# A perceiver layer on one core: the three quantised FFN weights are transposed inside the FFN instead of inside the self-attention

**Profiler page.** How to read it: one execution, slowest core, us unless ns; L and a number is a source line. 1 busy time by engine, 2 the same in 40 slices (tenths; PEclk the granted TensorE clock), 3 DMA queues, 4 the chain that set the end, 5 groups by cost and what they waited for, 6 DMA issues and landing times. The chain is left out here.

```text
span 1361.1 us, 21431 instructions
## 1 busy us (share of the span) xinstructions
PE 1265.4 (93%) x8447; PEld 1005.2 (74%) x8447; DVE 868.6 (64%) x1135; ACT 882.5 (65%) x1546; POOL 410.4 (30%) x370
## 2 busy tenths in 40 slices
PE   6999999999999999999999999999999979888663
PEld 5978787878787878697878787878788733657422
DVE  6467666666767676646676757675757645747266
ACT  7768677777777686767777777686858412525142
POOL 3515243343424251323333424251606022030000
PEclk9999999999999999999999999999999979997886
DMA  4000000000000012200000000000000064262000
GB/s 174 1 1 21 0 20 6 16 20 1 21 1 16 2 35 63 67 1 4 17 20 1 20 1 20 1 20 1 17 1 4 1 204 64 34 73 30 1 0 16
DMA packets 29683, 34.62 MB, mean 25 GB/s; under 512 B 3984, under 2 KB 26000, under 8 KB 29328
## 3 DMA queue, kind: packets, MB, share of 16 engines
q1 hardware_dynamic: 27536, 29.83, 8.4%
q0 software_dynamic: 2048, 3.43, 1.8%
HBM read 25.89 MB, written 0.52 MB: 19 GB/s over the span
## 5 line engine op out<-in xcount | busy, mean ns | idle before, releaser
L539 DVE TENSOR_TENSOR prob_sum<-prob_sum,probs 128x1024 f32<-128x1024 f32 x224 | 261.8, 1222 | 170.6 <-ACT probs L440 169.9
L346 POOL TENSOR_TENSOR k_split<-probs,k_split 64x512 fp32r<-64x512 f32 x128 | 164.7, 1287 | 358.3 <-ACT probs L402 356.8
L516 DVE TENSOR_REDUCE step_max<-scores_a 128x2 f32<-128x1024 f32 x128 | 156.6, 1224 | 90.3 <-PE scores_a L642 90.3
L348 POOL TENSOR_TENSOR k_split<-probs,k_split 64x512 fp32r<-64x512 f32 x128 | 164.7, 1286 | 9.6
L440 ACT ACTIVATE probs<-scores_a 128x1024 f32<-128x1024 f32 x98 | 100.6, 1026 | 93.2 <-PE scores_a L655 93.2
L516 DVE TENSOR_REDUCE step_max<-scores_b 128x2 f32<-128x1024 f32 x128 | 155.7, 1216 | 0.1
L440 ACT ACTIVATE probs<-scores_b 128x1024 f32<-128x1024 f32 x98 | 100.6, 1027 | 55.5 <-PE scores_b L655 55.5
L338 POOL TENSOR_TENSOR w_lo<-w_raw,w_hi 128x768 fp32r<-128x768 f32 x16 | 38.5, 2408 | 291.5 <-ACT w_hi L369 291.5
L666 PE MATMUL out_ps<-probs,v_near 128*64 128x256 f32 x1024 | 118.0, 382 | 0.0
L666 PE MATMUL out_ps<-probs,v_far 128*64 128x256 f32 x1024 | 118.0, 382 | 0.0
L654 PE MATMUL scores_a<-q_twice,k_split 128*128 128x256 f32 x392 | 100.4, 289 | 0.2 <-ACT probs L440 0.2
(11 more groups left out here) (228 smaller groups left out, 2871.0 us busy)
## 6 DMA issues: line engine op xcount, KB each, us to landing
ctx_rows<-in_ctx_dram SPq DMA_DIRECT2D x10, 512.0 KB, 3.9
w_raw<-in_L_xattn_w_v_dram SPq DMA_DIRECT2D x14, 256.0 KB, 3.2
probs<-in_ctx_dram SPq DMA_DIRECT2D x6, 512.0 KB, 6.7
grouped<-dots_sb SPq DMA_DIRECT2D x16, 136.0 KB
grouped<-dots_sb POOLq DMA_DIRECT2D x16, 136.0 KB, 13.1
w_raw<-in_L_xattn_w_q_dram SPq DMA_DIRECT2D x16, 128.0 KB, 2.2
w_raw<-in_L_xattn_w_k_dram SPq DMA_DIRECT2D x16, 128.0 KB, 2.3
wo_pair<-in_L_xattn_w_o_dram SPq DMA_DIRECT2D x16, 128.0 KB, 2.0
```

The costliest lines, as they stand in the source:

```text
L346: pool.tensor_tensor(k_split[DH:P, A, keys], staged[0:DH], k_split[0:DH, A, keys].bitcast(F32), ALU.subtract).then_inc(k_low, 1)
L348: pool.tensor_tensor(k_split[0:DH, B, keys], staged[DH:P], k_split[DH:P, B, keys].bitcast(F32), ALU.subtract).then_inc(k_low, 1)
L516: dve.tensor_reduce(step_max[:, :, 1 - h, j - 1], scores[h][:, :, :], X, ALU.max).then_inc(max_done, 1)
L539: dve.tensor_tensor(prob_sum[:, h, :], prob_sum[:, h, :], probs[:, j % 2, h, :], ALU.add).then_inc(sum_done, 1)
```

**Starting point.**

- time, median of 3: 1362.38 us (1362.26 to 1363.01)
- profiled execution: 1362.96 us, its span 1361.1 us
- PE busy over the span: 1265.4 us (93%)
- DVE / ACT / POOL busy: 868.6 / 882.5 / 410.4 us

**Task.**

```python
x = x + cross_attention(layernorm(x), ctx)          # untouched
x = x + self_attention(layernorm(x))                # talking heads, causal, 16 memory keys
x = x + ffn(layernorm(x), w_gate, w_up, w_down)

def ffn(x, w_gate, w_up, w_down):
    # W = lpbq_dequant(w): 4-bit values with one scale for each block of 32 inputs
    x = act_qdq(x)                                  # one scale for the whole tensor: max|x| / 32767
    up = act_qdq(x @ lpbq_dequant(w_up).T)
    gate = act_qdq(x @ lpbq_dequant(w_gate).T)
    sig = fixed_qdq_u16(sigmoid(gate))
    gate = act_qdq(gate * sig)
    o = act_qdq(gate * up)
    return o @ lpbq_dequant(w_down).T
```

**Modification.** The transposes and their copies are taken out of the self-attention. It now hands the quantised row-form weights (`hidden_w`, in a buffer that outlives it) to the FFN, whose own `ffn_wT` takes the transposed ones. In the FFN, PE's first instructions are the transposes of gate and up into banks 0 to 5, and ScalarE's first are the six copies. The down weight is transposed after the last up product, into banks 6 and 7.

```diff
 def self_attention(...):
...
-        wide = r.sbuf("wide", [P, 3 * FF * D // P])
-        hidden_w = [wide[:, n * FF * D // P:(n + 1) * FF * D // P] for n in (GATE, UP, DOWN)]
...
         def _(act):
...
-            def copy_weight(n, src):
-                act.wait_ge(hidden_made, n + 1)
-                copy(ffn_wT[:, n // WT_BANKS, n % WT_BANKS * 512:(n % WT_BANKS + 1) * 512], src
-                     ).then_inc(hidden_copied, 1)
-
-            for n in range(2 * WT_BANKS):
-                copy_weight(n, hidden_bank(n))
             for b in range(BATCH):
-                if b > 0:
-                    for n in range(2 * WT_BANKS, 3 * WT_BANKS):
-                        copy_weight(n, down_bank(n))
...
         def _(pe):
...
-            for m in (GATE, UP):
-                pe.wait_ge(hidden_chain, (m + 1) * W_OPS)
-                for k in range(4 * WT_BANKS):
-                    at = m * WT_BANKS + k // 4
-                    if k % 4 == 0 and at >= 4:
-                        pe.wait_ge(hidden_copied, at - 3)
-                    last = transpose_weight(pe, hidden_w[m], FC, k, hidden_bank(at)[:, k % 4 * P:(k % 4 + 1) * P], ident)
-                    if k % 4 == 3:
-                        last.then_inc(hidden_made, 1)
-            pe.wait_ge(hidden_copied, 2 * WT_BANKS)
             pe.wait_ge(wo_in, 16)
...
                 if b > 0:
                     pe.wait_ge(y_added, b * QT)
-                    pe.wait_ge(hidden_chain, 3 * W_OPS)
-                    for k in range(4 * WT_BANKS):
-                        out = down_bank(k // 4)[:, k % 4 * P:(k % 4 + 1) * P]
-                        last = transpose_weight(pe, hidden_w[DOWN], DC, k, out, ident)
-                        if k % 4 == 3:
-                            last.then_inc(hidden_made, 1)
...
-                    if n == first + RING - 1 and b > 0:
-                        pe.wait_ge(hidden_copied, 3 * WT_BANKS)
...
 def gated_ffn(...):
...
+        ffn_wT = r.sbuf("ffn_wT", [P, 3, FF * D // P])
...
+        def weight_bank(n):
+            return bank[n if n < 2 * WT_BANKS else 6 + n % 2]
...
         def _(act):
...
+            def copy_weight(n):
+                act.wait_ge(weight_made, n + 1)
+                act.activation(ffn_wT[:, n // WT_BANKS, n % WT_BANKS * 512:(n % WT_BANKS + 1) * 512],
+                               weight_bank(n)[:, :], ACT.Copy).then_inc(weight_copied, 1)
+
+            for n in range(2 * WT_BANKS):
+                copy_weight(n)
             act.wait_ge(moves_set, 2)
             act.activation(warm[:, 2:3], moves[:, 0:1], ACT.Sigmoid).then_inc(warmed, 1)
...
                 copy_hidden(FC + 3 + k, up[:, 3 + k, :])
+            for n in range(2 * WT_BANKS, 3 * WT_BANKS):
+                copy_weight(n)
             act.wait_ge(scaled, SCALED[UPS])
...
         def _(pe):
             mm = pe.matmul
+
+            def transpose_weights(n):
+
+                m, tiles = n // WT_BANKS, FC if n < 2 * WT_BANKS else DC
+                for k in range(4):
+                    last = transpose_weight(pe, hidden_w[m], tiles, n % WT_BANKS * 4 + k,
+                                            weight_bank(n)[:, k * P:(k + 1) * P], ident)
+                last.then_inc(weight_made, 1)
+
+            for n in range(2 * WT_BANKS):
+                transpose_weights(n)
             pe.wait_ge(norm_chain, NORMALISED)
...
             for n in range(2 * FC):
                 if n >= 6:
                     pe.wait_ge(hidden_copied, n - 5)
+                else:
+                    pe.wait_ge(weight_copied, max(WT_BANKS, n + 1))
...
+            for n in range(2 * WT_BANKS, 3 * WT_BANKS):
+                if n == 2 * WT_BANKS + 2:
+                    pe.wait_ge(weight_copied, n - 1)
+                transpose_weights(n)
             pe.wait_ge(hidden_copied, 2 * FC)
+            pe.wait_ge(weight_copied, 3 * WT_BANKS)
```

More of the change, by code:

```diff
@@ L840, in transpose_weight, with self_attention @@
     return pe.transpose(out, w[:, t * width + c * P:t * width + (c + 1) * P], ident[:, :])
-def self_attention(nc, w_q, w_kv, w_o, pre_proj, post_proj, mem_k, mem_v, w_gate, w_up, w_down, ffn_wT,
+def self_attention(nc, w_q, w_kv, w_o, pre_proj, post_proj, mem_k, mem_v, w_gate, w_up, w_down, hidden_w,
                    x_res, ident):
@@ L907, in self_attention @@
         hidden_chain = r.sem("hidden_chain")
-        hidden_made = r.sem("hidden_made2")
-        hidden_copied = r.sem("hidden_copied2")
         small_in = r.sem("small_in")
@@ L966, in projection_bank @@
             return bank[2 + n % 4 // 2][:, n % 2, :]
[L968 to L972, removed]
         def dot_keys(t):
@@ L1457, in _, with gated_ffn @@
                     output(n)
-def gated_ffn(nc, ffn_wT, x_res, out, ident):
+def gated_ffn(nc, hidden_w, x_res, out, ident):
     A_MAX = 2.0 ** 15 - 1.0
@@ L1495, in gated_ffn @@
         x_chain = r.sem("x_chain")
+        weight_made = r.sem("weight_made")
+        weight_copied = r.sem("weight_copied")
         hidden_made = r.sem("hidden_made")
@@ L1756, in perceiver_layer @@
         cross_attention(nc, x, ctx_1024, x_w_q, x_w_k, x_w_v, x_w_o, x_res, ident)
-        ffn_wT = r.sbuf("ffn_wT", [P, 3, FF * D // P])
-        self_attention(nc, a_w_q, a_w_kv, a_w_o, pre_proj, post_proj, mem_k, mem_v, w_gate, w_up, w_down, ffn_wT,
+        wide = r.sbuf("wide", [P, 3, FF * D // P])
+        hidden_w = [wide[:, n, :] for n in (GATE, UP, DOWN)]
+        self_attention(nc, a_w_q, a_w_kv, a_w_o, pre_proj, post_proj, mem_k, mem_v, w_gate, w_up, w_down, hidden_w,
                        x_res, ident)
-        gated_ffn(nc, ffn_wT, x_res, out, ident)
+        gated_ffn(nc, hidden_w, x_res, out, ident)
 _INS = ['x', 'ctx_1024', 'L0_xattn_w_q', 'L0_xattn_w_k', 'L0_xattn_w_v', 'L0_xattn_w_o', 'L0_attn_Wq',
```

**Estimate beforehand.** The prediction took the kernel around the change to be bound by a serial hand-over, not a busy engine. It summed 1362.4 - 3.7 - 2.1 = 1356.6 us, range 1354.0 to 1360.0.

**Outcome.** The edit hardly moved the run time (-0.3%).

| | before | after |
|---|---|---|
| time, median of 11 runs each | 1363.01 us (1360.52 to 1366.35) | 1358.7 us (1352.94 to 1362.17) |
| ratio | | 0.997, 95% interval 0.9958 to 0.9981 |
| profiled execution, its span | 1362.96 us, 1361.1 us | 1357.20 us, 1355.3 us |

The account below looks back on a forecast made before the run.

Parts of the forecast that it names:

- the first gap: Self-attention, ahead of the first batch's mixing: without the 24 gate and up transposes, mixing starts at about 1163.4, gaining 3.7 us.
- the second gap: Self-attention, ahead of the second batch's mixing: removing 12 down transposes gains 2.6 us, of which 2.1 us remain.
- that slack about covers the gain: Second batch's mixing: regrouping transfers moved until shortly after 1240, their first matmul ran at 1243.25, leaving room for the gain.
- half clock after the second gap: Second batch's mixing: 2.4 us more of it falls into PE's half-clock time, giving back some 0.5 us.
- No cost in the FFN: FFN: the moved transposes and copies fit where PE and ScalarE wait, off the path, so they add nothing.
- under 5 us at half: FFN start: the 24 transposes, 2.81 us at full clock, would take under 5 us at half clock.
- The clock as the thing that could move it: Gate and up products: 0.85 us each at half clock against 0.43, and the rise may come at another moment.
- The case in which the clock makes the kernel slower: Clock rises some 6 us later in gate and up products, stays low through second batch's mixing: 1363.8 us; slower given 0.03.

**Why the prediction was right in its total, and where it failed.**

The prediction was 1356.6 us, 5.8 us less than before. Measured was a ratio of 0.997, about 4.1 us less (2.6 to 5.7), with a median of 1358.7 us. The range of 1354 to 1360 us holds it. Of the two gains that the forecast was added up from, 3.7 and 2.1 us, only the first came; without the second the same sum would have given 1358.7 us, still inside the range. So the total was right although one of its two terms was not.

**The main cause of the gain is the first gap.** Before, PE transposed gate and up and ScalarE emptied the banks between the last projection copy and the first mixing matmul; that distance was 4.55 us and is 0.78 us now, 3.77 us less. With only these 24 transposes moved and the down weight left in the self-attention, the kernel took 1357.55 us against 1361.51, ratio 0.9972, 3.8 us: all of the measured effect within the noise. The prediction had 3.7 us for this gap, by taking the copy's end as the release, and that step held.

**The step that failed is the second gap.** The prediction counted 2.1 us for taking 12 transposes out ahead of the second batch's mixing, and said of the transfers that the second half needs: "that slack about covers the gain". In the measurements it covered none of it. With only the down weight moved the kernel took 1361.39 us against 1361.51, ratio 0.9998, and PE waited 2.53 us at the ninth mixing step for the regrouping transfers. From the second batch's first dots to that step it took 44.72 us without the transposes and, with only gate and up moved, 44.81 us with them. The regrouping transfers start behind the dots, and in all four profiles with full transfers their last bytes moved 42.8 to 43.6 us after the first dots, whether PE had the transposes to do or not. With about half the bytes in the second half's transfers (part of the result left out) the same move made the kernel faster by 3.3 us, ratio 0.9976, while half the bytes without the move gave 1.0002. From the dots to the ninth step the move then gained 2.3 us, and in the whole change 2.9 us, so the 2.1 us were not too large; what was wrong is that the transfers would let them through. The gain was lost to transfers that had finished only just in time before.

The misreading can be named. The slack was read, in one profile, from the end of DMA activity shortly after 1240 us to the ninth step's matmul at 1243.25. Two things are missing. In the changed kernel the matmul came 1.3 us after the last bytes had moved, and with only the down weight moved 1.3 us too, so an end of activity is not yet a landing. And that profile had a stretch at clock 0.65 behind the dots which made PE late, 46.32 us from dots to ninth step against 44.8 to 44.9 in the other kernels with down transposes in this place; the apparent slack was partly a slow PE. With 1.3 us for the landing its slack was an estimated 1.5 us, where the last bytes moved at 1240.4. With only gate and up moved the last bytes moved at 1235.6 and the ninth step came at 1237.65. This leaves an estimated slack of 0.7 us by the same measure; against the 44.72 and 44.88 us at which the two waiting kernels got their data it leaves none. So without the slow stretch the slack was an estimated 0 to 0.7 us, against 2.3 to 2.9 us that the move gives.

**The wait then cost a little more.** PE came out of 2.75 us of idling at half clock, and from the ninth step to the FFN took 37.53 us, against 36.6 us in each kernel without the wait. Over the 3.2 us behind the wait the clock was 0.51 in the changed kernel and 0.53 with only the down weight moved; in the other five profiles it was 1.00 over the same stretch. The prediction expected half clock after the second gap and priced it at 0.5 us, but not this second stretch. From the dots to the FFN, moving the down weight with full transfers is a loss of 0.7 to 1.0 us against the two profiles that kept the down transposes here and had no slow stretch behind the dots; in the time it is no difference (0.9988 to 1.0009). The first gap's 3.8 us less such a loss is about 3 us, which lies inside the measured interval of 2.6 to 5.7 us.

**No cost in the FFN: right.** The gate products started 12.35 to 12.75 us after the FFN did in every kernel, whether 24 transposes stood at the start or none, and ScalarE still idled 2.77 us ahead of its next dependent work after the three late copies. From there to the down products it took 53.2 to 53.6 us with the 12 late transposes and 53.6 to 54.1 us without them. The first stage waits for the normalisation and the maximum over all tokens, not for PE. One estimate on the way was too low: 24 transposes "under 5 us at half" clock, where 12 of them took 2.79 us at half clock before the second batch's mixing, so 24 would take an estimated 5.6 us, more than the 4.78 us until PE was next needed. It did no harm, as they ran at full clock, in 2.81 us, in each of the three kernels that have them there.

**The clock as the thing that could move it: right in kind.** It moved single profiles by 1 to 1.8 us at several places, but in kernels with and without the change alike. The down products with their output took 12.14 and 12.21 us in two kernels and 13.46 to 13.66 us in five, among them the kernel before with nothing but lighter transfers. The case in which the clock makes the kernel slower didn't come. Whether the first batch's mixing loses a few tenths for good when no transposes keep PE busy ahead of it stays open: it took 30.0 to 30.7 us in three profiles without them and 29.0 to 30.2 us in four with them, one execution each. The clock fell to 0.50 in it in all of these but the profile of the kernel before, which is the one with 29.0.

Of the 5.8 us between the two profiled spans, 3.08 us were already there at the last projection copy, ahead of everything that was changed. In the seven profiles of this study that copy starts anywhere from 1159.50 to 1163.24 us. That the pair of profiles shows just the predicted 5.8 us is a coincidence, and no step is borne out by it.

**What to carry to other kernels.**

Work that stands between two stages and could stand in an idle stretch of a later one can be worth its full distance, as the 3.77 us were here, if nothing else is due at that moment. Before counting it, follow the next few waits downstream and ask of each transfer whether it lands independently of the engine that you speed up. Take its landing from the first matmul that waits for it in some kernel, not from the end of DMA activity, and take slack from more than one profile when the clock varies. Here moving gate and up alone gives all of the gain. The down weight's move paid only together with a lighter regrouping, which left part of the result out; whether a faster or earlier regrouping of all of it would do the same was not measured.

**What the runs showed that I had not expected.**

- Two waits of 2.5 to 2.75 us for transfers each cost 0.8 to 0.9 us more after they ended. In the changed kernel PE's clock is still 0.91 over the last 1.5 us of the wait and 0.51 in the 3.2 us behind it.
- The first batch's mixing dips to half clock in the middle of work. Windows after, about 4 to 8 us into the mixing:

```profile
core 0: us, PE busy (x) PEld busy (x) DVE busy (x) ACT busy (x) POOL busy (x), PEclk, DMA share, GB/s
1164.20:1165.20 1.00, 0.95 (x4) 0.95 (x5) 0.90 (x5) 0.64 (x4) 0.00 (x0) 0.50 0.52 56
1165.20:1166.20 1.00, 1.00 (x7) 1.00 (x6) 0.33 (x2) 0.79 (x5) 0.00 (x0) 0.50 0.58 80
1166.20:1167.20 1.00, 1.00 (x7) 1.00 (x7) 0.79 (x4) 0.06 (x1) 0.00 (x0) 0.50 0.59 57
1167.20:1168.20 1.00, 1.00 (x8) 0.90 (x8) 0.79 (x4) 0.97 (x5) 0.00 (x0) 0.86 0.71 51
```

  Ahead of the fall PE has one gap of over a microsecond in this mixing, as it waits for VectorE's scaling. The kernel before has the same gap, and its clock stayed at 1.00 through the same steps. First the row after, then the row before:

```profile
1163.04 0.71 PE L1341 MATMUL bank<-kron_scaled,expd 128*128 128x128 f32 x4 [1.23 <-DVE kron_scaled L1203]
...
1169.91 0.71 PE L1361 MATMUL bank<-kron_scaled,expd 128*128 128x128 f32 x4 [1.23 <-DVE kron_scaled L1223]
```

  The kernels that kept the gate and up transposes show 0.93 over 1158 to 1182 in three of their four profiles too, so the dip isn't the change's doing. What decides on it these traces don't show.
- When the clock comes back varies between executions of the same work: the down products start at half clock in all profiles, and rise early enough to save 1.3 to 1.5 us in two of the seven. The Trainium skill, "TensorE: Matmul & The Clock Gate", section "What's actually happening", says that this moment depends on where the first matmul falls in the clock gate's own period. The traces agree in so far as it varies with no change of the FFN's instructions: 12.14 us for the down products and output in the kernel before, 13.66 us in the same kernel with lighter transfers. The gate's period itself no run here shows.
- Code that is the same in all seven kernels, the cross-attention and the projections, ends anywhere within 3.7 us. For a change worth 4 us of 1360, two profiles compared by their spans show little; the same pair compared stage by stage shows the first gap to 0.01 us.
